# Attention sums turned to query rows: one product per head, 16 reciprocals a row, and the residual on VectorE

## The chip, the cores and the metric

One NeuronCore of a Trainium2 chip runs the whole program. The metric is the device time of one execution in microseconds (us). The engines are PE (TensorE, matrix products), DVE (VectorE), ACT (ScalarE), POOL (GpSimd) and SP (SyncE, which here issues transfers only). Each works through its own queue in order; between them they wait on counting semaphores.

## The reference, cut to what matters

```python
x = x + attention(layernorm(x), ctx, ctx, w_q, b_q, w_k, b_k, w_v, b_v, w_o, b_o)
x = x + moe(layernorm(x), gate, wg, wu, wd)

# attention: x is (32, 128, 128): 32 sequences of 128 rows; 16 heads of width 8
scores = einsum('bhqd,bhkd->bhqk', query, key) / sqrt(8)
scores = where(causal, scores, -inf)
y = einsum('bhqk,bhkd->bhqd', softmax(scores), value) @ w_o.T + b_o

# moe: 8 experts of hidden width 512, the two best of each token, weights by softmax over the two
out = sum over the two experts e of  p_e * (silu(x @ wg_e.T) * (x @ wu_e.T)) @ wd_e.T
```

## The kernel before, in words

Three stages follow each other. **Setup** (0 to about 72 us) loads x and the context in groups of four blocks (a block is one sequence of 128 rows), takes the layernorm statistics (`moments(p)`, L1114, and `inverse_root(p)` on DVE, with a square root on ACT, `root(p)`), normalises on ACT, turns on PE, projects to queries, keys and values, and stacks queries and keys by head (`stack`, L628 and L631). x comes in five parts `XP`; the inverse roots are taken over four ranges `RP`, of blocks 0-3, 4-7, 8-15 and 16-31. `moments(2)`, `moments(3)` and `moments(4)` stand before `project(0)`, `project(1)` and `project(2)` in DVE's queue. Meanwhile POOL splits the expert weights into a high and a low half (L446 to L450), in instructions of 1 to 2 us.

**Attention** (about 72 to 244 us) runs over 64 units; unit u is half of block b = u // 2, with 8 of the 16 heads. All engines go through the units in the same order:

- DVE takes the negated maximum over keys of each row of each head, `maxima(u)` (L1192), from the scores in PSUM.
- PE turns them into a row (L780), ACT copies that row (`negT`, L1027), and PE adds it to the scores, `shift(u)` (L689). PE has in the meantime written the next unit's mask (L671) and scores (L679), and this unit's scores turned, with keys on the partitions.
- ACT takes the exponential of the turned and shifted scores (`pr`, L1036).
- PE multiplies the exponentials, `pv(u)`: four products of width 8, spread with zeros to 32 rows (`vz`, filled by ACT's `spread`, L970), give the numerators (L703); four products with ones (`oz`) give the denominators, each repeated over the head's 8 rows (L706). Both have head rows on partitions and queries on columns, in the bank M0.
- After both units of a block, DVE inverts all 128 x 128 denominators, `invert(b)` (L1199), and multiplies, `norm(b)` (L1205), which gives the turned attention output oT. PE's first `pv` of the next block waits for this, since it overwrites M0.
- PE projects oT, `project_out(b)` (L715, L716), ACT copies the result to `pj` (L1005), POOL adds it to x, `residual(b)` (L489), DVE takes the second layernorm's statistics (`moments(b)`, L1212 and L1214).

Beside this runs the router work, four blocks at a time: POOL's inverse root (L496 to L508), ACT's normalised rows (L988), a turn and the logits on PE (L722, L728), choice, ranks and positions on DVE and POOL, and POOL's scatter of the rows to their expert's slots in HBM (L545). From unit 51 on DVE also builds the tables of expert tiles (L1280 to L1315), in a chain of small instructions. The order of all side work is written out by hand: functions `u_project`, `u_moments`, `u_turn` and so on (L76 to L165) say in which unit a step stands, and each engine's `aside(u)` issues what is due. In DVE's loop the order is aside(u), invert and norm of block (u - 3) // 2 if u is odd, maxima(u + 1). In PE's loop it is aside(u), the turned maxima (L780), masks and scores, shift(u), pv(u - 1).

**Experts** (about 244 to 440 us) go over 39 tiles of 256 rows, with high and low halves in 16 bits; the first 16 tiles carry the rest of the router's work in their slots (`SLOT`). A last part adds the expert outputs to x and stores it.

## Time and profile before

| what | value |
|---|---|
| time, median of 3 runs | 470.03 us (467.55 to 474.54) |
| time of the profiled execution | 467.54 us |
| its span, first to last instruction | 465.7 us |
| mean granted PE clock | 0.943 |
| PE busy | 376.2 us (81% of the span) |
| DVE busy | 353.8 us (76%) |
| ACT busy | 293.9 us (63%) |
| POOL busy | 259.8 us (56%) |

The profile shows one execution. Busy time is the sum of an engine's instructions on its rows; matrix products are pipelined and overlap each other, so that PE's busy time is not PE at its peak. A mean duration runs from an instruction's start to its end, and the next one of the same engine may begin before that. The granted clock is a share of full speed. "Idle before" is what an engine stood still ahead of a group of instructions, and the name behind the arrow is what ended most of that.

### The profile page before, as it was taken

To read this page: it belongs to the slowest core of one execution; us is meant where nothing else is said; L and a number is where in the kernel's file an instruction comes from. 1 tells how busy PE (TensorE), PEld (TensorE's weight loads), DVE (VectorE), ACT (ScalarE), POOL (GpSimd) and SP (SyncE) were. 2 spreads that over 40 slices of the span, in tenths; PEclk is the share of its full clock that TensorE was granted. 3 is DMA by queue.
4 is the path that set the end of the run, shared out by engine and by line. 5 is a ranking of instruction groups with operands and counts; after the bars stand their busy time and mean duration, and the time that the engine had idled before them with its cause. 6 is when DMAs were issued, how large, how long until landed. Compare 5 with 4: busy or idle time off the path is not lost.

```text
span 465.7 us, 18993 instructions
## 1 busy us (share of the span) xinstructions
PE 376.2 (81%) x7098; PEld 297.8 (64%) x7099; DVE 353.8 (76%) x821; ACT 293.9 (63%) x686; POOL 259.8 (56%) x374
## 2 busy tenths in 40 slices
PE   4585987999989999987878788789899899999500
PEld 2132445767768777776657677677788789899400
DVE  6896895788899898899976877777676666667236
ACT  3476875777986767766655574557667676766300
POOL 5798951215267685866563777677754435534400
PEclk9877995999999999999999999999999999999855
DMA  8576900000000011100500112222333212211078
GB/s 297 214 213 155 322 16 1 4 4 4 4 4 27 29 39 33 34 28 26 121 26 13 37 48 64 61 77 78 109 113 99 70 46 63 58 53 36 31 236 310
DMA packets 23502, 37.32 MB, mean 80 GB/s; under 512 B 3872, under 2 KB 14240, under 8 KB 23168
## 3 DMA queue, kind: packets, MB, share of 16 engines
q1 hardware_dynamic: 16192, 16.84, 12.1%
q0 software_dynamic: 6368, 17.90, 11.7%
q10 hardware_dynamic: 864, 1.48, 1.0%
q8 instruction: 56, 0.92, 0.8%
q14 instruction: 22, 0.18, 0.1%
HBM read 22.51 MB, written 14.78 MB: 80 GB/s over the span
## 4 chain that ended last, share of the span: by engine, by line
PE 39%; DVE 35%; ACT 10%; issue 8%; DMA 6%; SPq 1%; POOL 1%; ACTq 1%; DVEq 0%; POOLq 0%
DVE negx L1192 7%; DVE rden L1199 6%; DVE vz L1352 6%; PE M L703 5%; PE R L835 5%; PE R L821 4%; ACT pr L1057 4%; PE M L706 4%; PE R L823 3%; PE R L822 3%; DVE pr L1357 2%; DMA qc<-ys 2%; PE R L671 2%; DMA small<-in_small 2%; PE R L679 2%
## 5 line engine op out<-in xcount | busy, mean ns | idle before, releaser
L553 POOL DMA_INDIRECT ys<-kc,early x78 | 80.0, 1025 | 65.5 <-ACT kc L1064 47.2
L1192 DVE TENSOR_REDUCE negx<-R 128x8 bf16<-128x1024 f32 x64 | 78.0, 1219 | 16.1 <-PE R L679 15.4
L1057 ACT ACTIVATE pr<-vz 128x512 f16<-128x512 f32 x78 | 49.1, 630 | 59.8 <-DVE vz L1352 56.7
L1357 DVE TENSOR_TENSOR pr<-vz,pr 128x512 f16<-128x512 f32 x78 | 54.3, 696 | 42.7 <-ACT pr L1057 42.7
L545 POOL DMA_INDIRECT slots<-rows,posi x64 | 64.6, 1010 | 26.3 <-issue 16.8
L1036 ACT ACTIVATE pr<-R 128x1024 f32<-128x1024 f32 x64 | 65.6, 1024 | 19.0 <-PE R L689 16.6
L835 PE MATMUL R<-wdx,pr 128*128 x936 | 59.9, 221 | 8.0 <-DVE pr L1357 5.9
L703 PE MATMUL M<-pr,vz 128*32 128x128 f32 x1024 | 54.0, 282 | 11.8 <-DVE oT L1205 11.4
L1352 DVE SCALAR_TENSOR_TENSOR vz<-R,qc 128x512 f32<-128x512 f32 x78 | 53.7, 688 | 12.4 <-ACT qc L1052 10.0
L835 PEld LDWEIGHTS R<-wdx,pr 128*128 128x128 f16 x936 | 55.6, 99 | 11.2 <-issue 10.2
L706 PE MATMUL M<-pr,oz 128*32 128x128 f32 x1024 | 52.4, 275 | 0.0
L821 PE MATMUL R<-qc,wgh 128*128 128x256 f16 x156 | 42.8, 275 | 9.9 <-issue 8.0
L1052 ACT ACTIVATE qc<-R 128x512 f32<-128x512 f32 x78 | 45.9, 588 | 1.7 <-PE R L823 1.5
L823 PE MATMUL R<-qc,wgl 128*128 128x256 f16 x156 | 42.5, 273 | 0.0
L823 PE MATMUL R<-qc,wul 128*128 128x256 f16 x156 | 42.5, 273 | 0.0
L822 PE MATMUL R<-qc,wgh 128*128 128x256 f16 x156 | 42.5, 273 | 0.0
L822 PE MATMUL R<-qc,wuh 128*128 128x256 f16 x156 | 42.5, 273 | 0.0
L821 PE MATMUL R<-qc,wuh 128*128 128x256 f16 x156 | 42.5, 273 | 0.0
L703 PEld LDWEIGHTS M<-pr,vz 128*32 128x32 f32 x1024 | 25.7, 110 | 21.1 <-DVE oT L1205 16.9
L1027 ACT ACTIVATE negT<-M 128x128 bf16<-128x128 f32 x64 | 17.6, 276 | 30.2 <-PE M L780 29.9
L489 POOL TENSOR_TENSOR x<-pj,x 128x128 f32<-128x128 f32 x32 | 14.8, 462 | 34.0 <-ACT pj L1005 33.8
L1199 DVE RECIPROCAL rden<-M 128x128 f32<-128x128 f32 x32 | 30.6, 955 | 1.8 <-PE M L706 1.1
(194 smaller groups left out, 917.1 us busy)
## 6 DMA issues: line engine op xcount, KB each, us to landing
early<-slots SPq DMA_DIRECT2D x39, 132.0 KB, 2.4
qc<-ys SPq DMA_DIRECT2D x16, 256.0 KB, 4.8
slots<-wdx POOLq DMA_DIRECT2D x1, 2112.0 KB, 13.3
ctxT<-in_ctxT SPq DMA_DIRECT2D x8, 256.0 KB, 5.7
rows<-in_wgT POOLq DMA_DIRECT2D x4, 512.0 KB, 5.8
rows<-in_wuT POOLq DMA_DIRECT2D x4, 512.0 KB, 5.2
wdx<-in_wdT POOLq DMA_DIRECT2D x1, 2048.0 KB, 10.4
out<-x SPq DMA_DIRECT2D x8, 256.0 KB, 4.4
```

Source lines behind the costliest of these rows:

```text
L545: pool.indirect_dma_start(out=slots[:, :], out_offset=bass.IndirectOffsetOnAxis(ap=posi[:, ring, k, i:i + 1], axis=0), in_=rows[:, ring, i ...
L553: pool.indirect_dma_start(out=ys[:, :], out_offset=bass.IndirectOffsetOnAxis(ap=xt[:, ring, h, P:P + 1].bitcast(I32), axis=0), in_=yw[:, r ...
L703: pe.matmul(M0[32 * g:32 * g + 32, NUM], vz[:, b % VR, g, 32 * s:32 * s + 32], pr[:, half, 4 * i + g, :], start=(s == 0), stop=True, skip_ ...
L706: mm = pe.matmul(M0[32 * g:32 * g + 32, DEN], oz[:, s, :], pr[:, half, 4 * i + g, :], start=False, stop=True, skip_group_check=True)
L821: pe.matmul(dst, w_h, xth[:, par], start=True, stop=False)
L822: pe.matmul(dst, w_h, xtl[:, par], start=False, stop=False)
L823: mm = pe.matmul(dst, w_l, xth[:, par], start=False, stop=True)
L835: mm = pe.matmul(PT[:, par, th * P:th * P + P], h[:, 2 * par + c // 2, c % 2, th * P:th * P + P], w, start=(c + k + th == 0), stop=(c == F ...
L1036: act.activation(pr[:, u % 2, :, :].rearrange("p (k h) c -> p k (h c)", k=2), R[:, 2 * ((u + 2) % 3):2 * ((u + 2) % 3) + 2, :], ACT.Exp).t ...
L1057: act.activation(hidh[:, 2 * par + hf], hid[:, 2 * par + hf], ACT.Identity).then_inc(s_hh, 1)
L1192: dve.tensor_reduce(negx[:, half, 64 * half:64 * half + 64].rearrange("p (i w) -> p i w", i=2)[:, :, 0:HG], R[:, 2 * ((u + 2) % 3):2 * ((u ...
L1352: dve.scalar_tensor_tensor(hid[:, 2 * par + hf, :, :].rearrange("p c t -> p (c t)"), S[:, 2 + hf, :], HSCALE / WSCALE, sg[:, hf, :], ALU.m ...
```

## The change

The values are stored in thirds `va`: for each pair of heads 27 columns, namely 8 of the first head, a one, 9 zeros, 8 of the second head, a one. So 32 columns taken from the right place give the four column groups of a product one head's values with its column of ones, or the second head's shifted by nine rows. `pv(u)` is then two times four products instead of four times four, and the denominator of a head is one row beside its eight numerator rows. ACT copies both halves (256 columns) to `xs` (`copy_heads`), PE turns them by two transposes into M0's other half (`turn_heads`), with queries on partitions; DVE inverts 16 numbers a row and multiplies with a broadcast (`invert`, `norm`), which gives the output `ov` with queries on partitions; PE turns it once more (`turn_output`), ACT copies it to oT, and the projection stands one unit later than before. `spread` and the zero-filled `vz` and `oz` go.

In PE's loop the turned maxima now stand behind masks and scores, and pv(u - 1) ahead of shift(u). In DVE's loop invert and norm stand ahead of aside(u). The residual is added on DVE, at the head of `moments(b)`, in place of POOL. In the setup all `moments` stand before `project(0)` on DVE, one inverse root covers blocks 8 to 31, and ACT scales wq and its bias in place of DVE.

```diff
-RP = ((0, 4), (4, 8), (8, 16), (16, 32))
+RP = ((0, 4), (4, 8), (8, 32))
...
+def u_heads(b):
+    return 2 * b + 4 if b < NB - 1 else SLOT
 def u_project(b):
-    return 2 * b + 4 if b < NB - 1 else SLOT
+    return 2 * b + 5 if b < NB - 1 else SLOT + 1
...
-            def residual(b):
-                pool.wait_ge(s_pjc, b + 1)
-                pool.tensor_tensor(x[:, b, :], pj[:, b % 2, :], x[:, b, :], ALU.add).then_inc(s_x2, 1)
...
                 pe.wait_ge(s_pr, u + 1)
-                pe.wait_ge(s_vz, b + 1)
+                after(pe, s_no, b)
                 for i in range(2):
-                    s = 2 * half + i
                     for g in range(HG):
-                        pe.matmul(M0[32 * g:32 * g + 32, NUM], vz[:, b % VR, g, 32 * s:32 * s + 32], pr[:, half, 4 * i + g, :],
-                                  start=(s == 0), stop=True, skip_group_check=True)
-                    for g in range(HG):
-                        mm = pe.matmul(M0[32 * g:32 * g + 32, DEN], oz[:, s, :], pr[:, half, 4 * i + g, :],
-                                       start=False, stop=True, skip_group_check=True)
+                        at = b * BW + (2 * g + half) * PW + 9 * i
+                        mm = pe.matmul(M0[32 * g:32 * g + 32, half * P:half * P + P], va[:, at:at + 32], pr[:, half, 4 * i + g, :],
+                                       start=(i == 0), stop=True, skip_group_check=True)
                 mm.then_inc(s_pv, 1)
+            def turn_heads(b):
+                pe.wait_ge(s_xc, b + 1)
+                for half in range(2):
+                    mm = pe.transpose(turned_heads.rearrange("p (g h) r -> p g h r", h=2)[:, :, half, :],
+                                      xs[:, half * P:half * P + P], identf)
+                mm.then_inc(s_y2, 1)
+            def turn_output(b):
+                pe.wait_ge(s_no, b + 1)
+                pe.transpose(turned_output(b), ov[:, b % 2, :], identf).then_inc(s_ot, 1)
...
                 if u < NU:
+                    pe.matmul(M1[:, MAXT:MAXT + P], negx[:, u % 2, :], identb, start=True, stop=True).then_inc(s_mT, 1)
+                if u >= 1:
+                    pv(u - 1)
+                if u < NU:
                     shift(u)
-                if u >= 1:
-                    after(pe, s_no, (u - 1) // 2)
-                    pv(u - 1)
+                if u >= 2 and u % 2 == 0:
+                    turn_heads((u - 2) // 2)
...
+            def copy_heads(b):
+                act.wait_ge(s_pv, 2 * b + 2)
+                after(act, s_y2, b)
+                act.activation(xs[:], M0[:, 0:2 * P], ACT.Identity).then_inc(s_xc, 1)
...
+                if u >= 2 and u % 2 == 0:
+                    copy_heads((u - 2) // 2)
                 act.wait_ge(s_sh, u + 1)
...
             def invert(b):
-                dve.wait_ge(s_pv, 2 * b + 2)
-                dve.reciprocal(rden[:], M0[:, DEN]).then_inc(s_rd, 1)
+                dve.wait_ge(s_y2, b + 1)
+                dve.reciprocal(rden[:].rearrange("p (n i) -> p n i", i=2), byhead[:, :, :, DK]).then_inc(s_rd, 1)
             def norm(b):
                 dve.wait_ge(s_rd, b + 1)
-                after(dve, s_pj, b - 1)
-                dve.tensor_tensor(oT[:, b % 2, :], M0[:, NUM], rden[:], ALU.mult).then_inc(s_no, 1)
+                after(dve, s_ot, b - 1)
+                dve.tensor_tensor(ov[:, b % 2, :].rearrange("p (n i d) -> p n i d", i=2, d=DK), byhead[:, :, :, 0:DK],
+                                  rden[:].rearrange("p (n i) -> p n i", i=2).unsqueeze(3).to_broadcast([P, HU, 2, DK]),
+                                  ALU.mult).then_inc(s_no, 1)
             def moments(b):
                 q, i = b // 4, b % 4
+                dve.wait_ge(s_pjc, b + 1)
+                dve.tensor_tensor(x[:, b, :], pj[:, b % 2, :], x[:, b, :], ALU.add).then_inc(s_x2, 1)
                 dve.wait_ge(s_x2, b + 1)
...
             for u in range(NU):
-                aside(u)
                 if u % 2 == 1 and u >= 3:
                     invert((u - 3) // 2)
                     norm((u - 3) // 2)
+                aside(u)
                 if u + 1 < NU:
                     maxima(u + 1)
...
             moments(2)
+            moments(3)
+            moments(4)
             project(0, first=True, root=2)
-            moments(3)
             project(1)
-            moments(4)
-            project(2, root=3)
+            project(2)
```

## Rows read from the trace of the kernel before

**Rows 1.** Chain that ended last, attention loop: start us, us, engine, tile, line.

```profile
82.46 0.97 DVE rden L1199
...
203.08 0.97 DVE rden L1199
...
238.76 0.97 DVE rden L1199
```

**Rows 2.** Busy time by stage: columns in the first line.

```profile
core 0: us, PE busy (x) PEld busy (x) DVE busy (x) ACT busy (x) POOL busy (x), PEclk, DMA share, GB/s
120.00:160.00 40.00, 37.25 (x1222) 29.81 (x1220) 35.94 (x87) 31.70 (x82) 23.27 (x51) 1.00 0.06 18
```

**Rows 3.** Groups by line, 73 to 241 us: count, busy us, mean ns, idle before, releasers.

```profile
L1192 DVE TENSOR_REDUCE negx<-R 128x8 bf16<-128x1024 f32 x64 | 78.0, 1219 | 16.1 <-PE R L679 15.4
L1036 ACT ACTIVATE pr<-R 128x1024 f32<-128x1024 f32 x64 | 65.6, 1024 | 19.0 <-PE R L689 16.6
L703 PE MATMUL M<-pr,vz 128*32 128x128 f32 x1008 | 53.2, 282 | 11.8 <-DVE oT L1205 11.4 <-issue 0.2
L706 PE MATMUL M<-pr,oz 128*32 128x128 f32 x1008 | 51.6, 275 | 0.0
...
L1199 DVE RECIPROCAL rden<-M 128x128 f32<-128x128 f32 x31 | 29.6, 955 | 1.7 <-PE M L706 1.1
...
L489 POOL TENSOR_TENSOR x<-pj,x 128x128 f32<-128x128 f32 x30 | 13.9, 462 | 29.3 <-ACT pj L1005 29.1
...
L1205 DVE TENSOR_TENSOR oT<-M,rden 128x128 f32<-128x128 f32 x31 | 9.0, 291 | 1.1
...
L1005 ACT ACTIVATE pj<-M 128x128 f32<-128x128 f32 x30 | 8.1, 272 | 0.0
```

**Rows 4.** One block in order of time: start us, us, engine, line, operation.

```profile
157.93 0.39 PE L689 MATMUL R<-negT,tables 32*128 32x128 bf16 x8
158.35 1.02 ACT L1036 ACTIVATE pr<-R 128x1024 f32<-128x1024 f32 x1 [0.24 <-PE R L689]
158.54 0.29 DVE L1205 TENSOR_TENSOR oT<-M,rden 128x128 f32<-128x128 f32 x1
...
158.89 0.43 PE L703 MATMUL M<-pr,vz 128*32 128x128 f32 x8 [0.58 <-DVE oT L1205]
...
160.25 0.27 PE L722 MATMUL M<-first,rows 128*128 128x128 f32 x1
...
160.65 0.40 PE L671 MATMUL R<-tables 32*128 32x128 bf16 x16
...
161.31 1.22 DVE L1192 TENSOR_REDUCE negx<-R 128x8 bf16<-128x1024 f32 x1
...
162.57 0.96 DVE L1199 RECIPROCAL rden<-M 128x128 f32<-128x128 f32 x1
```

**Rows 5.** Setup in order of time, from POOL, DVE and PE: columns as above.

```profile
17.10 2.12 POOL L450 TENSOR_TENSOR wgl<-rows,wgh 128x1024 f16<-128x1024 f32 x1
...
17.42 1.82 DVE L1122 SCALAR_TENSOR_TENSOR nr<-mv,rstd 128x8 f32<-128x8 f32 x1
...
19.68 2.44 DVE L1125 SCALAR_TENSOR_TENSOR nm<-mv,rstd 128x8 f32<-128x8 f32 x1
...
26.64 1.64 DVE L1111 BATCH_NORM_STATS2 stats<-x 128x6 f32<-128x128 f32 x8
...
25.96 1.09 PE L628 MATMUL R<-early,stackk 32*128 32x512 f16 x4 [1.70 <-ACT qc L918]
...
45.85 0.72 PE L628 MATMUL R<-early,stackk 32*128 32x512 f16 x4
...
68.24 0.79 PE L628 MATMUL R<-early,stackk 32*128 32x512 f16 x4
```

**Rows 6.** Setup: a reciprocal of 16 columns, an ACT copy of 512.

```profile
37.51 0.25 DVE L1121 RECIPROCAL rstd<-sd 128x16 f32<-128x16 f32 x1
...
41.01 0.60 ACT L913 ACTIVATE v<-M 128x512 f32<-128x512 f32 x1
```

More of the change, by code:

```diff
@@ L33 @@
 NU = 2 * NB
-VR = 4
+PW = 27
+BW = HU * PW
 TW = 256
@@ L222, in build @@
         pr = sb("pr", [P, 2, HU, P])
-        rden = sb("rden", [P, P])
+        rden = sb("rden", [P, H])
         oT = sb("oT", [P, 2, P])
@@ L418, in _ @@
             pool.memset(scale[:], WSCALE)
-            pool.memset(oz[:], 0.0).then_inc(s_setq, 1)
-            pool.wait_ge(s_setq, 3)
-            for s in range(4):
-                ins = pool.memset(oz[:, s, DK * s:DK * s + DK], 1.0)
-            ins.then_inc(s_setq, 1)
+            pool.memset(va[:, NB * BW:], 0.0).then_inc(s_vzero, 1)
             pool.memset(pre[:], 0.0)
@@ L572, in _ @@
                             scatter(q, i)
-                for b in due(u, u_add, NB):
-                    residual(b)
                 for j in due(u, u_result, EARLY):
@@ L741, in aside @@
                 after(pe, s_pjc, before(u, u_project, NB))
+                after(pe, s_otc, before(u, u_heads, NB))
                 after(pe, s_rTc, before(u, u_turn, NB))
@@ L744, in aside @@
                 after(pe, s_rkc, before(u, u_rank, NQ))
+                for b in due(u, u_heads, NB):
+                    turn_output(b)
                 for b in due(u, u_project, NB):
@@ L755, in turn_tile @@
                 pe.wait_ge(s_xt[ring], count)
+                if isinstance(j, int) and j == 2:
+                    pe.wait_ge(s_otc, NB)
                 after(pe, s_th, j)
@@ L912, in values @@
                 act.wait_ge(s_kv, i + 1)
-                act.activation(v[:, i * GB:i * GB + GB, :], M1[:].rearrange("p (b d) -> p b d", b=GB), ACT.Identity).then_inc(s_v, 1)
+                act.activation(thirds[:, i * GB * HU:(i + 1) * GB * HU, 0:3:2, 0:DK], M1[:].rearrange("p (n i d) -> p n i d", i=2, d=DK),
+                               ACT.Identity).then_inc(s_v, 1)
             def stacked(i, w):
@@ L936, in _ @@
             act.wait_ge(s_w, 16)
+            act.activation(bqs[:], bias[:, 0:1], ACT.Identity, scale=SCORE_SCALE)
+            act.wait_ge(s_w2, 16)
+            act.activation(wq, wq, ACT.Identity, scale=SCORE_SCALE).then_inc(s_set, 1)
             keys(0)
@@ L991, in aside @@
             def aside(u):
-                projected, turned, logit, ranked = (due(u, u_project, NB), due(u, u_turn, NB), due(u, u_logits, NB),
-                                                    due(u, u_rank, NQ))
+                headed, projected, turned, logit, ranked = (
+                    due(u, u_heads, NB), due(u, u_project, NB), due(u, u_turn, NB), due(u, u_logits, NB), due(u, u_rank, NQ))
+                for b in headed:
+                    act.wait_ge(s_ot, b + 1)
                 for b in projected:
@@ L1002, in aside @@
                     act.wait_ge(s_rk, q + 1)
+                for b in headed:
+                    after(act, s_pj, b - 1)
+                    act.activation(oT[:, b % 2, :], turned_output(b), ACT.Identity).then_inc(s_otc, 1)
                 for b in projected:
@@ L1019, in rows_of @@
                     normal_rows(b)
-            act.wait_ge(s_vzero, 1)
-            for b in range(VR):
-                spread(b)
             act.wait_ge(s_wd, 16)
@@ L1028, in _ @@
                 aside(u)
-                if u % 2 == 0 and VR <= u // 2 + 2 < NB:
-                    spread(u // 2 + 2)
                 for q in due(u, u_count, NQ):
```

57 lines of the change are left out of this document (26 added, 31 removed).

## The prediction

> **What bounds the kernel now.** I read the profile in four steps. First the chain that ended last, between 82 and 241 us, the attention loop: it passes through the reciprocal rden (L1199) once in each of the 32 blocks. From the first to the 25th are 24 blocks in 120.62 us, 5.03 us a block; from there to the 31st, where vector engine DVE also builds tables, 6 blocks take 35.68 us, 5.95 each [rows 1]. Second, busy time by stage: in a plain stretch of the loop DVE is busy 35.94 us of 40, TensorE (PE) 37.25, scalar engine ACT 31.70 [rows 2]. None is full, so the period is a round trip between engines, and the next view has to show it.
>
> Third, one block in order of time [rows 4]. The odd maxima L1192 start at 161.31; the reciprocal follows 1.26 us later, at 162.57; it lasts 0.96 and the product oT begins 0.03 after it. One block earlier oT begins at 158.54, and PE, which had nothing else to do in its queue, starts the probability products L703 at 158.89 (0.35 later). The next masks L671 start at 160.65 (1.76 later: products 0.88, projection, router and the turned maxima 0.88), and the maxima of that unit start at 161.31 (0.66 later). 1.26 + 0.99 + 0.35 + 1.76 + 0.66 = 5.02: the whole period. So what is shortened between the maxima and the next masks comes off the time, as long as another round trip does not become longer.
>
> Fourth, the setup. DVE does statistics in the middle of the projections: two more groups of 8 blocks, of which one is shown (1.64 us, and as much again for its aggregation and the like makes 2.2) [rows 5]. The key stacking L628 of group 1 starts at 25.96, that of group 3 at 45.85, that of group 7 at 68.24: 9.95 us for each of the first two groups, and 5.60 for each of the later four [rows 5]. In that difference, 8.7 us, DVE, ACT and PE stand behind the inverse roots.
>
> **The change, part by part.** *Products.* Before, each unit issues two groups of four products L703 and two of L706 [rows 3]; a group's row is 0.43 long L703 [rows 4], the next begins halfway through it, so four take some 0.88 us of PE. One product of width nine that carries its own column of ones replaces each pair: 0.44 a unit, 0.88 a block saved on PE. The spreading of v on ACT goes too; 0.2 a block, off the path.
>
> *The turn.* Added a block: one ACT copy of 256 columns, two PE transposes, one more transpose, one ACT copy of 128. ACT's copy of 128 columns is 0.272 L1005 [rows 3], of 512 columns 0.60 [rows 6]: on the line between, 256 columns cost 0.38; the bounds are the two ends. A transpose is the row L722, 0.27 to its end [rows 4], and takes some 0.14 of PE's queue; bounds 0.10 to 0.27. ACT's second copy of 128 lies beside other work.
>
> *Reciprocal.* 128 columns cost 0.955 [rows 3]. Sixteen columns are the setup's L1121, 0.25 [rows 6]. From PSUM and strided, not shown: between 0.15 and 0.35; I take 0.25. The product with a broadcast stays at its 0.29 L1205 [rows 3].
>
> *Residual on DVE.* GpSimd (POOL) takes 0.462 for it L489 [rows 3]; on DVE the nearest row is L1205, 0.29, of the same size but reading PSUM. I take 0.23, bounds 0.15 to 0.46. It stands ahead of bn_stats, between the even and the odd maxima, where DVE waits for PE's scores anyway: even maxima start to odd maxima start is at least 1.94 (below), of which the maxima take 1.219 [rows 3] and residual, statistics and aggregation some 0.6. The cover is 0.1 us, and more when PE is late; without it 0.6 a block. The residual's wait for pj moves with it: on DVE it holds back the ranking and the next maxima, should ACT's copy be late. POOL loses that wait and the 0.46, and the scatters behind it in its queue start sooner; they issue no more than before.
>
> *Port.* In setup the DVE instruction L1122, two small SBUF operands, lasted 1.82 us while POOL's L450 ran from 17.10 to 19.22 [rows 5]; the next such one, L1125, lasted 2.44. The residual is an instruction of that kind. The Trainium skill, SBUF — State Buffer, section Who interferes with whom, says that a DVE instruction with two SBUF inputs and a GpSimd instruction that reads SBUF exclude each other; by that rule, the trace agrees, and it speaks against this part of the change. In the loop the large POOL instructions are few, so the sum takes 0.05 a block for it.
>
> *Order on PE.* In unit u the masks and scores come ahead of the turned maxima (0.15 earlier for DVE), the products ahead of the shift. Two waits are added: PE's two turns wait for ACT's copy, and PE's queue behind them holds the asides and the next masks; the output turn is followed one unit later by the projection. DVE's reciprocal waits for the turns, and the even products (block b+1) wait, as before, for the norm.
>
> *The new round trip*, plain block, from the even masks: masks and scores 0.46 (the 0.66 above less the last score's own 0.2), turned maxima 0.15; products at 0.61. Their results come 0.70 later (0.44, the last group's tail and the hand-over), ACT copies 0.38 and hands over in 0.06: 1.75. The shift, 0.31, is done in this time, so PE stands still 0.4. Two turns 0.28, projection 0.35: the odd masks start at 2.38. Meanwhile DVE: the turns' results at 2.36, reciprocal 0.25, product 0.29, hand-overs 0.09: norm done at 2.99, when PE is at 2.38 + 0.61 = 2.99 for the even products. Just in time. The odd masks lead to maxima 0.66 later, these last 1.22 and hand over in 0.06: 1.94, and the next even masks start. Sum 4.32. ACT's trip: shift to exponentials 0.42 157.93 to 158.35 [rows 4], exponentials 1.024 [rows 3], next products: also about 4.3, with nothing to spare.
>
> Router work comes on top. Before, a plain block is 4.80 (5.02 less some 0.22 of router work on PE) and the mean 5.03, so it costs 0.23. In the new trip PE's asides and ACT's row normalisation ahead of the heads' copy both lie on it, and DVE's ranking has less to hide behind: 0.23 to 0.55, I take 0.38. Period 4.70, saving 0.33 in each of 24 to 25 blocks: 8 us. In the table stretch DVE is the busy one; it saves 0.955 - 0.25 - 0.23 = 0.48 a block for about 6.5 blocks: 3 us. After the last unit copy, turns and one more hop stand ahead of the first expert tile: +0.5.
>
> *Setup.* The statistics of blocks 8 to 31 in one go put 4.45 us of DVE ahead of the first turned copy. The wait for them ended at 22.12 (L1125 [rows 5]); it now ends between 23 and 26 according to how POOL's instructions meet the five small ones: +1 to +4, I take +2.5. After it, the 8.7 us of excess over two groups are gone: -6.2. Context tiles and weights load at the same time and may not come faster, so I take -5, bounds -8 to 0. Scaling of wq on ACT, the memsets and the values in thirds cost nothing: ACT waits for its first keys, DVE for x; without that cover, 1 us.
>
> **Sum.** -8 - 3 + 0.5 - 5 + 1 (port contention, over 32 blocks at 0.05, less what is hidden) = -14.5. The execution profiled took 467.54 us (span 465.7 and 1.8 around it); that gives 453. The three runs' median is 470.03, 2.5 higher; runs of the changed kernel may lie as much above the sum, and the range carries it.
>
> **The rivals.** *PE and DVE gain more* (chance 0.20). If ACT's copies and the turns overlap the shift fully, the plain trip falls to 1.94 + 2.1 and the router work hides: period 4.35, 0.68 x 25 = 17, tables 3 to 4, setup 6: 441. For it: DVE's whole work a block, now 35.94/40 x 5.03 = 4.52, falls to 4.05. Against: PE's queue stands in front of the turns.
>
> *The loop hardly moves* (0.20). Router work 0.55 and late ACT copies: 4.95; then only tables, setup and 2 us: 458, and up to 465 where the setup gains nothing. For it: ACT's copy stands behind row normalisation.
>
> *Port* (0.06). By the two long rows each residual may lose up to a large POOL instruction; if the mean loss is 0.39 us and half is not covered, 32 x 0.2 = 6: 459.
>
> *Slower: ACT's copy of the heads becomes the bound* (0.09). Place: PE's queue at the turns. Copy queued behind row normalisation, output copy and negated maxima; products follow shifts, exponentials are late, and the next copy is late again. Price: once PE stands there more than 0.75 us instead of 0.4, the period is over 5.03; at 1.7 us it is 6.0, and with half of the blocks so the mean is some 5.4, +10 in the loop, nothing back in the tables, +2 in the setup: 480. Against: ACT is busy 79% only.
>
> *The change doesn't do what it says* is not open for the products and reciprocals, which are plainly fewer; it is for the statistics, if the last x parts land after 19 us; that is in the second rival.
>
> **How the numbers follow.** The forecast itself, 453, has 0.45, its own range 447 to 459. The range given, 440 to 464, takes in the first and most of the second rival and leaves out some 0.2: slower, half of the high tail, a little below. What a measurement of this kernel tells from no change is about 2%, so faster means below 460.6: all of the first (0.20), 0.43 of the forecast, 0.07 of the second and of the port rival; 0.70. Slower than 479.4 or so: 0.07; the rest, 0.23, lies within.
>
> **What would show it.** Right: the reciprocal's row at 0.2 to 0.3; residual row about 0.23; intervals of the norm at 4.7 and in the table stretch at 5.4; the setup's last stacking some 5 us earlier than 68.24; PE idle 0.4 a block ahead of the turns, released by ACT. Wrong: intervals near 5, PE waiting over 1 us for the copy, residual rows near 0.6, or the wait for the statistics ending after 26. A lower granted clock in the loop would also break it; here it is 1.00 [rows 2].

## The result, and the profile after

The change takes 461.24 us (median of 18 runs, 458.92 to 468.42) against 468.75 for the kernel before in the same comparison, ratio 0.9855 (95% interval 0.9831 to 0.9879): 6 to 8 us faster, or 1.4%, where 14.5 us were forecast, 3.1%. The interval leaves no doubt of a gain, but it is less than the 2% that the prediction asks of "faster" (below 460.6). The profiled execution took 460.38 us, span 458.3, 7.4 less than the span before. A ratio leaves out executions that were disturbed.

Eight durations by line in the change, 69 to 234 us; columns as in [rows 3]:

```profile
L1206 DVE TENSOR_REDUCE negx<-R 128x8 bf16<-128x1024 f32 x64 | 78.2, 1222 | 13.9 <-PE R L676 13.0
L1052 ACT ACTIVATE pr<-R 128x1024 f32<-128x1024 f32 x64 | 65.6, 1025 | 12.6 <-PE R L686 11.9 <-issue 0.4
L702 PE MATMUL M<-pr,va 128*32 128x128 f32 x1024 | 42.2, 283 | 1.9 <-ACT pr L1052 0.6
...
L710 PE MATMUL M<-first,xs 128*128 128x128 f32 x64 | 14.3, 306 | 5.2 <-ACT xs L985 4.5
...
L985 ACT ACTIVATE xs<-M 128x256 f32<-128x256 f32 x32 | 12.5, 391 | 2.5 <-PE M L702 2.3
...
L1219 DVE TENSOR_TENSOR ov<-M,rden 128x128 f32<-128x128 f32 x32 | 9.3, 291 | 1.3 <-DVE rden L1213 0.2
...
L1227 DVE TENSOR_TENSOR x<-pj,x 128x128 f32<-128x128 f32 x30 | 8.7, 290 | 0.0
...
L1213 DVE RECIPROCAL rden<-M 128x16 f32<-128x16 f32 x32 | 8.2, 255 | 9.0 <-PE M L710 8.5
```

The reciprocal fell from 0.955 [rows 3] to 0.255 us, 2016 recorded products L703 and L706 became 1024 L702, and DVE waits for PE's turns (8.5 us) where it waited hardly at all. Busy time by stage in the change, columns as in [rows 2]:

```profile
70.00:74.00 4.00, 3.02 (x74) 2.12 (x74) 1.63 (x3) 1.30 (x2) 0.00 (x0) 0.50 0.02 4
74.00:78.00 4.00, 3.85 (x83) 2.58 (x83) 2.37 (x2) 2.48 (x6) 0.00 (x0) 0.65 0.00 0
120.00:160.00 40.00, 37.31 (x990) 26.60 (x986) 33.64 (x100) 32.74 (x88) 22.27 (x46) 1.00 0.07 22
230.00:238.00 8.00, 6.27 (x47) 4.44 (x46) 3.46 (x13) 4.93 (x10) 0.77 (x4) 0.57 0.03 9
```

Between 120 and 160 us PE is as busy as before (37.31 against 37.25 [rows 2]), with 990 products of all kinds for 1222: the change left PE no more idle time. DVE became lighter (33.64 for 35.94), ACT heavier (32.74 for 31.70).

Where the 7.4 us of span lie, by the starts of single instructions (block 0's reciprocal is the first; a block's interval runs from one reciprocal to the next):

| stretch | before | change | difference | forecast |
|---|---|---|---|---|
| start to first maxima (setup) | 72.13 | 69.11 | -3.0 | -5 |
| first maxima to reciprocal 0 | 10.33 | 9.28 | -1.05 | in the loop |
| blocks 0 to 7, each | 4.93 | 4.63 | -2.1 in all | 4.70 |
| blocks 7 to 24 (router), each | 5.07 | 5.02 | -0.9 in all | 4.70 |
| blocks 24 to 31 (tables), each | 5.81 | 5.36 | -3.2 in all | -3 |
| reciprocal 31 to first expert tile on DVE | 1.20 | 2.91 | +1.7 | +0.5 |
| expert tiles and end | 220.7 | 221.8 | +1.1 | 0 |

Interval of undisturbed blocks without router work ("plain"): 4.77 before, 4.66 in the change, repeated to 0.01 six times. One such block of the change in order of time:

```profile
92.39 0.40 PE L668 MATMUL R<-tables 32*128 32x128 bf16 x16
...
92.95 0.23 PE L814 MATMUL M<-tables,negx 128*128 128x128 bf16 x1
93.06 1.23 DVE L1206 TENSOR_REDUCE negx<-R 128x8 bf16<-128x1024 f32 x1 [0.31 <-PE R L676]
93.11 0.65 PE L702 MATMUL M<-pr,va 128*32 128x128 f32 x16
...
93.69 0.40 PE L686 MATMUL R<-negT,tables 32*128 32x128 bf16 x8
94.01 0.34 PE L717 MATMUL M<-first,ov 128*128 128x128 f32 x1
94.12 1.02 ACT L1052 ACTIVATE pr<-R 128x1024 f32<-128x1024 f32 x1 [0.46 <-PE R L686]
94.20 0.39 DVE L1227 TENSOR_TENSOR x<-pj,x 128x128 f32<-128x128 f32 x1
94.34 0.40 PE L668 MATMUL R<-tables 32*128 32x128 bf16 x16
...
94.90 0.23 PE L814 MATMUL M<-tables,negx 128*128 128x128 bf16 x1
...
95.20 0.64 PE L702 MATMUL M<-pr,va 128*32 128x128 f32 x16
...
95.78 0.40 PE L686 MATMUL R<-negT,tables 32*128 32x128 bf16 x8
95.91 0.38 ACT L985 ACTIVATE xs<-M 128x256 f32<-128x256 f32 x1 [0.30 <-PE M L702]
...
96.35 0.44 PE L710 MATMUL M<-first,xs 128*128 128x128 f32 x2 [0.18 <-ACT xs L985]
96.62 0.22 PE L724 MATMUL M<-bobr,tables 128*128 128x128 bf16 x1
96.68 0.44 PE L725 MATMUL M<-second,oT 128*128 128x128 f32 x2
...
97.05 0.40 PE L668 MATMUL R<-tables 32*128 32x128 bf16 x16
```

From one odd masks (92.39) to the next (97.05) a chain closes: masks and scores 0.56, turned maxima 0.16, products 0.58, shift and exponentials to the next products 1.51 (93.69 to 95.20), products to turns 1.15, turns 0.27, projection 0.43. Sum 4.66. PE waits only a little in it: the products at 95.20 come 0.30 after the turned maxima where those at 93.11 come 0.16 after theirs, so 0.14 of waiting for the exponentials, and 0.18 ahead of the turns at 96.35. The sizes behind the operands, 128x32 or 32x128 (written `128*32` and `32*128`), are called the kind of a product below: the part of the array that one product takes; `128*128` is the whole array.

### The profile page after: what moved, and what is told of

Same layout as the page of the kernel before. It is cut to its first block, busy times and chain, and to the rows that moved or that the text cites. A ratio compares the mean times of both kernels' runs of the same rounds, so it can differ in the third digit from the quotient of the medians.

```text
span 458.3 us, 17308 instructions
## 1 busy us (share of the span) xinstructions
PE 376.4 (82%) x6170; PEld 282.9 (62%) x6171; DVE 333.5 (73%) x847; ACT 300.8 (66%) x719; POOL 247.2 (54%) x338
## 4 chain that ended last, share of the span: by engine, by line
PE 42%; DVE 20%; ACT 19%; issue 11%; DMA 6%; ACTq 1%; SPq 1%; POOL 0%; DVEq 0%; POOLq 0%
PE R L849 6%; DVE va L1370 5%; PE M L702 5%; PE R L835 5%; PE R L837 4%; PE R L836 4%; ACT pr L1073 4%; ACT pr L1052 4%; PE M L710 3%; DMA qc<-ys 3%; PE R L668 3%; DVE pr L1375 3%; DVE negx L1206 2%; DMA small<-in_small 2%; PE R L686 2%
## 5 line engine op out<-in xcount | busy, mean ns | idle before, releaser
L552 POOL DMA_INDIRECT ys<-kc,early x78 | 81.4, 1044 | 63.7 <-ACT kc L1080 46.8
L1073 ACT ACTIVATE pr<-va 128x512 f16<-128x512 f32 x78 | 49.1, 630 | 60.3 <-DVE va L1370 59.5
L1206 DVE TENSOR_REDUCE negx<-R 128x8 bf16<-128x1024 f32 x64 | 78.2, 1222 | 13.9 <-PE R L676 13.0
L1375 DVE TENSOR_TENSOR pr<-va,pr 128x512 f16<-128x512 f32 x78 | 54.4, 697 | 42.9 <-ACT pr L1073 42.5
L849 PE MATMUL R<-wdx,pr 128*128 x936 | 58.7, 219 | 8.0 <-DVE pr L1375 5.3
L1370 DVE SCALAR_TENSOR_TENSOR va<-R,qc 128x512 f32<-128x512 f32 x78 | 53.7, 688 | 15.3 <-ACT qc L1068 10.6
L702 PE MATMUL M<-pr,va 128*32 128x128 f32 x1024 | 42.2, 283 | 1.9 <-ACT pr L1052 0.6
L487 POOL TENSOR_TENSOR wdx<-wdx 128x512 f16<-128x512 f32 x8 | 9.3, 1157 | 45.9 <-ACT wdx L995 45.9
L668 PE MATMUL R<-tables 32*128 32x128 bf16 x1024 | 27.2, 221 | 3.9 <-DVE negx L1206 3.8
L702 PEld LDWEIGHTS M<-pr,va 128*32 128x32 f32 x1024 | 24.6, 111 | 7.7 <-ACT pr L1052 4.4
L835 PEld LDWEIGHTS R<-qc,wgh 128*128 x156 | 15.2, 98 | 19.7 <-issue 18.2
```

Of the source, the lines that this page charges most:

```text
L552: pool.indirect_dma_start(out=ys[:, :], out_offset=bass.IndirectOffsetOnAxis(ap=xt[:, ring, h, P:P + 1].bitcast(I32), axis=0), in_=yw[:, r ...
L702: mm = pe.matmul(M0[32 * g:32 * g + 32, half * P:half * P + P], va[:, at:at + 32], pr[:, half, 4 * i + g, :], start=(i == 0), stop=True, s ...
L835: pe.matmul(dst, w_h, xth[:, par], start=True, stop=False)
L849: mm = pe.matmul(PT[:, par, th * P:th * P + P], h[:, 2 * par + c // 2, c % 2, th * P:th * P + P], w, start=(c + k + th == 0), stop=(c == F ...
L1073: act.activation(hidh[:, 2 * par + hf], hid[:, 2 * par + hf], ACT.Identity).then_inc(s_hh, 1)
L1206: dve.tensor_reduce(negx[:, half, 64 * half:64 * half + 64].rearrange("p (i w) -> p i w", i=2)[:, :, 0:HG], R[:, 2 * ((u + 2) % 3):2 * ((u ...
```

## The experiments

Each ratio is to the kernel before on the same chip. "Router" and "tables" are us a block in the stretches of the table above, "plain" the interval of blocks without router work, from the one profile of each kernel.

**The order on PE put back.** In the change:

```diff
                     pe.wait_ge(s_nm, u + 1)
+                    pe.matmul(M1[:, MAXT:MAXT + P], negx[:, u % 2, :], identb, ...).then_inc(s_mT, 1)
...
                 if u < NU:
-                    pe.matmul(M1[:, MAXT:MAXT + P], ...).then_inc(s_mT, 1)
+                    shift(u)
                 if u >= 1:
                     pv(u - 1)
-                if u < NU:
-                    shift(u)
```

> The changed kernel with PE's order in a unit put back: turned maxima ahead of masks and scores, shift ahead of the products; the rest as changed. Theory A (the new order is part of the loss: the shift stands behind ACT's copy of the negated maxima after the products, 0.24 us of PE per unit in the changed trace, 57 times): gains at least 3 us, about 457 us. Theory B (the order is worth what the prediction said, 0.15 us a unit for DVE, and the bound is the amount of work in PE's queue): loses 3 to 8 us, 464 to 469.

467.16 us, ratio 0.9985 (0.9959 to 1.0011), as theory B expected: the new order is worth 0.013, 6 us, and without it the change is worth nothing. Plain blocks took 5.09 on the mean, router 5.26, tables 5.37. Its waits, 70 to 238 us (us in total, times, longest):

```profile
PE M L710 <- ACT xs L984: 15.1, 30, 0.5
```

PE's idle time at the turns, released by ACT's copy, is 15.1 us there and 4.5 in the change (row L710 above). That is 0.5 a block against 0.14. With the products ahead of the shift, PE does the shift while ACT copies.

**The residual on POOL again**, in the unit of the later projection.

```diff
-                dve.wait_ge(s_pjc, b + 1)
-                dve.tensor_tensor(x[:, b, :], pj[:, b % 2, :], x[:, b, :], ALU.add).then_inc(s_x2, 1)
...
+                for b in due(u, u_project, NB):
+                    residual(b)          # on POOL, behind the scatters
```

> The changed kernel with the residual added on POOL again, in the unit of the projection. If DVE or the shared port bounds the stretch with router work: gains 2 to 8 us. If PE's queue bounds it, DVE has room for the residual: within 1.5 us of the changed kernel, 460 to 463.

482.8 us, ratio 1.0234 (1.0169 to 1.0300), router 5.86, slower than either expectation. Its waits, 70 to 238 us (total, times, longest), and a stretch of POOL and DVE:

```profile
DVE st L1235 <- POOL x L493: 17.2, 13, 3.0
```

```profile
127.72 1.05 POOL L500 TENSOR_TENSOR seed<-var,mhalf 128x4 f32<-128x4 f32 x1
...
130.47 0.45 POOL L493 TENSOR_TENSOR x<-pj,x 128x128 f32<-128x128 f32 x1
130.95 0.29 DVE L1235 BATCH_NORM_STATS2 st<-x 128x6 f32<-128x128 f32 x1 [3.02 <-POOL x L493]
```

POOL's inverse root (127.72 to 130.47) stands ahead of the residual in its queue, and DVE stands behind it with the next maxima. With the projection one unit later, only one unit is left between it and the statistics, and in this place in POOL's queue the residual comes too late. A place ahead of the inverse root, or statistics one unit later, was not tried, so it isn't shown that the residual has to be on DVE.

**The setup put back** (`RP` in four ranges, `moments` between the projections, and ACT's roots and waits to match).

```diff
-            moments(3)
-            moments(4)
             project(0, first=True, root=2)
+            moments(3)
             project(1)
-            project(2)
+            moments(4)
+            project(2, root=3)
```

> The changed kernel with the statistics of x staged as before (three groups between the projections, four inverse roots). The trace shows 3.0 us gained at the first score maxima. If that is the setup edit's worth: 464 to 465. If the prediction's 5 us was right and a slow clock took 2 of them: 466. If the clock and the arrival of the small tables make it all: 461.

466.33 us, ratio 0.9928 (0.989 to 0.9965), first maxima at 71.12 instead of 69.11. By the ratios the setup is worth 0.0073, 3.4 us, with some 2 us either way from the two intervals. Over all profiles of this document the first maxima start at 68.9 to 71.5, median 69.3, in the thirteen kernels with the new setup, and at 70.9 to 76.6, median 71.7, in the seven with the old one: 2.4 us.

**The kernel before without its denominators' products, and with 16 reciprocals**: what the change saves, without what it adds. The three kernels leave the denominators out in whole or in part, and their attention output is wrong by it.

```diff
-                    for g in range(HG):
-                        mm = pe.matmul(M0[32 * g:32 * g + 32, DEN], oz[:, s, :], ...)
...
-                dve.reciprocal(rden[:], M0[:, DEN]).then_inc(s_rd, 1)
+                dve.reciprocal(rden[:, 0:H], M0[:, P:P + H]).then_inc(s_rd, 1)
```

> The kernel before without the denominator products (L706) and with a reciprocal of 16 of the 128 columns; the attention output is left wrong, nothing is turned. It is what the change saves on PE and DVE without what it adds. By the round trip of the prediction (0.88 on PE and 0.70 on DVE a block off a path of 5.02) the period falls to DVE's own floor or ACT's trip of 4.0 to 4.3 and the time to 438 to 445. If another resource (ACT's trip, router work) holds the loop anyway: 455 or more, and then the turns cost nothing.

> The kernel before without the denominator products alone, all 128 columns still inverted (the attention output is wrong by it). It saves 0.88 us of PE a block, of which the prediction put 0.44 on the round trip: 0.44 x 31 = 14 us at most, 455. If PE's saving is worth nothing while DVE's long reciprocal stands there: 466 to 469; then the gain of 19 us without products and reciprocals is DVE's.

> The kernel before with a reciprocal of 16 of the 128 columns alone, all products kept (the attention output is wrong by it). The denominator products alone gave 4.6 us, both together 19. If the two savings lie one behind the other on one round trip, this gives the rest, 14 to 15 us, 454. If each hides the other (two bounds close together), it gives clearly less than 14: 458 to 463.

Both: 448.97, ratio 0.9620 (0.9571 to 0.9670), plain 4.30, router 4.64. The products alone: 463.88, 0.9887 (0.9837 to 0.9936), plain 4.43, router 4.89, tables 6.12. The reciprocal alone: 458.76, 0.9808 (0.9758 to 0.9859), plain 4.66 on the mean, router 4.84, tables 5.07. All three fell short of the time that the round trip of the prediction gives (438 to 445, 455 and 454). So 0.88 us less of PE a block gives 0.34 in a plain block and 0.18 in the router stretch, and nothing beside the tables (6.12 for 5.81); the reciprocal gives 0.74 there. The two add up within their intervals: 0.0113 + 0.0192 against 0.038. Removing work without adding any is worth some 18 us. The change with the old setup (0.9928) keeps 3.4 of them: copies, turns, the output turn and the residual on DVE give back some 14, and that with the new order on PE, worth 6, already counted in.

**Is PE's queue on the path?** One group of four products more in each unit, 0.44 us a block, in the change and in the kernel before. In the change a head's numerators and denominator both double, so that its output stays; in the kernel before only the denominator does, and the output is wrong.

```diff
+                for g in range(HG):
+                    mm = pe.matmul(M0[...], va[:, at:at + 32], pr[:, half, 4 + g, :], start=False, ...)
```

> The changed kernel with one more group of four products in each unit (the second group twice; the output is wrong by it): 0.22 us of PE a unit, 0.44 a block. Theory P (PE's queue is the bound of the changed loop, in the unit that turns and, with router work, in the other too): 0.3 to 0.44 a block in full, +10 to +14 us, 471 to 475. Theory W (waits between ACT, PE and DVE bound it, with room on PE): +0 to +6.

> The kernel before with the same 0.22 us of PE more in each unit (one denominator group twice). There only the products of the even unit lie on the round trip over the reciprocal, and PE waits for DVE in between: theory P +5 to +8 us, half of what the changed kernel shows. If the two kernels lose the same, PE was the bound before as well and the change only moved work about in its queue.

Change: 470.47, ratio 1.0031 (1.0004 to 1.0058), 0.0176 or 8 us more. Plain intervals, by the reciprocal:

```profile
89.21 0.26 DVE L1217 RECIPROCAL rden<-M 128x16 f32<-128x16 f32 x1 [0.88 <-PE M L714]
...
94.31 0.26 DVE L1217 RECIPROCAL rden<-M 128x16 f32<-128x16 f32 x1 [0.87 <-PE M L714]
```

5.10 for 4.66: the 0.44 in full; router 5.33, +0.31, tables 5.50, +0.14. Before: 476.82, ratio 1.0135 (1.0075 to 1.0194), 6 us more, plain 5.21 for 4.77, the 0.44 in full too and not the half that was expected, router +0.39. Both kernels pay for products added, while products removed give back less than half: another chain stands just behind.

The third group tells one thing more. A unit of this kernel (L702 two groups, L706 the third):

```profile
97.56 0.64 PE L702 MATMUL M<-pr,va 128*32 128x128 f32 x16
98.02 0.40 PE L706 MATMUL M<-pr,va 128*32 128x128 f32 x8
98.36 0.40 PE L686 MATMUL R<-negT,tables 32*128 32x128 bf16 x8
```

The shift starts 0.80 after the first product with three groups and 0.58 with two (95.20 to 95.78 above); the medians over the loop are 0.796 and 0.578. So a group takes 0.22, and 0.14 comes on top once, between the last group and the shift.

**Is DVE on the path?** A DVE copy of 128 columns, 0.289 us, ahead of each reciprocal of the change.

```diff
+                dve.tensor_copy(scratch[:], M0[:, 2 * P:3 * P])
                 dve.reciprocal(rden[:]..., byhead[:, :, :, DK]).then_inc(s_rd, 1)
```

> The changed kernel with one more DVE instruction a block, a copy of 128 columns of PSUM ahead of the reciprocal, 0.2 to 0.3 us. If DVE and the chain to the norm have room, as PE's queue bounds the turning unit: within 2 us of 461. If that chain is on the path: +0.2 to +0.3 a block, 467 to 470.

464.33, ratio 0.9883 (0.9837 to 0.9928), 0.0028 from the change and within the intervals. Plain 4.66 and router 5.01, both as in the change; tables 5.55, +0.19. The norm has 0.3 us of room in the loop, none beside the tables. The rows of the change say the same: the norm ends at 92.74 for products at 93.11.

**Taking pieces out of the chain.** The turns behind the next unit's side work; ACT's row normalisation of one copy instead of two (which leaves the second expert's rows at zero, so that the output is wrong); the bias added to x by POOL so that PE's L724 goes; and two combinations.

```diff
-                if u >= 2 and u % 2 == 0:
-                    turn_heads((u - 2) // 2)      # now behind aside(u) of the next unit
```

> The changed kernel with the turning of the heads moved in PE's queue: behind the asides of the next unit, ahead of its wait for the maxima, so that projection and router products are issued while ACT copies. Theory C (PE's queue bounds the unit that turns: 2.71 us against 1.95 of the other, and PE stands 0.2 to 0.45 us before the turns): gains 0.2 to 0.3 us a block, 5 to 8 us, about 455. Theory D (the chain products, copy, turns, reciprocal, norm, next products bounds it): a later turn moves that chain, no gain or a loss, 461 to 466.

> The changed kernel with ACT writing one copy of the normalised rows in place of two (the second expert's rows stay zero, so half of the expert work is on zeros): 0.59 us of ACT becomes about 0.33 in each block. If ACT's row normalisation ahead of the heads' copy and of the negated maxima makes the 0.39 us that a block costs more with router work: gains 3 to 6 us, 455 to 458. If PE's queue makes it: within 1.5 us of 461.

> The changed kernel with the output bias added to x by POOL beforehand, 32 instructions of 0.46 us, so that PE issues one product less in each projection (L724, 0.10 to 0.19 us of its queue with its weights) and the splitting of the bias into halves goes. Theory P: -0.1 to -0.19 a block, 457 to 459. Theory W: no gain, 461, or a loss if POOL's additions block DVE's residual.

> The changed kernel with both earlier edits: heads turned behind the next unit's asides, and the output bias added to x by POOL. If the stretch with router work (5.02 us a block, unmoved by each edit alone) stands under two bounds that nearly coincide, PE's queue and the chain to the norm, both edits together bring it to 4.85 to 4.9 and the time to 457 to 458. If something else sets it: 5.0 again and 461 to 464.

> The same with ACT writing one of the two copies of the normalised rows (the second expert's rows stay zero). All three together take 0.1 us off PE's queue, 0.2 to 0.4 off PE's standing before the turns, and 0.26 off ACT. Coinciding bounds: 4.7 to 4.8 a block with router work, 453 to 456. Something else, such as POOL's router chain: still 4.95 or more.

| kernel | us | ratio (interval) | plain | router | tables |
|---|---|---|---|---|---|
| the change | 461.24 | 0.9855 (0.9831 to 0.9879) | 4.66 | 5.02 | 5.36 |
| turns late | 463.93 | 0.9888 (0.9841 to 0.9936) | 4.49 to 4.80 | 5.02 | 5.45 |
| one row copy | 463.13 | 0.9848 (0.9791 to 0.9906) | 4.66 | 4.99 | 5.47 |
| bias in x | 464.61 | 0.9890 (0.9843 to 0.9937) | 4.56 | 5.00 | 5.51 |
| turns late, bias in x | 459.79 | 0.9852 (0.9805 to 0.9898) | 4.6 | 4.95 | 5.47 |
| the same, one row copy | 461.00 | 0.9846 (0.9791 to 0.9901) | 4.56 | 4.92 | 5.60 |

Only the bias product's 0.10 comes off the plain block as the chain says. None differs from the change by more than its interval, and the two combinations miss the router stretch that was expected of them (4.95 for 4.85 to 4.9, 4.92 for 4.7 to 4.8).

**The projection into PE's waiting time.** The chain has one piece that could stand elsewhere: the projection, 0.43, behind the shift, where PE waits for ACT's copy.

```diff
                 if u < NU:
                     shift(u)
+                for b in due(u + 1, u_project, NB):     # with its waits, for u + 1 < NU; aside(u) keeps the last ones
+                    project_out(b)
                 if u >= 2 and u % 2 == 0:
                     turn_heads((u - 2) // 2)
```

> The changed kernel with the projection of a block moved one place forward in PE's queue: behind the shift and ahead of the two turns, where PE waits 0.18 us for ACT's copy, instead of behind the turns and ahead of the next masks. Theory A: a plain block is one closed chain over PE's queue and ACT's exponentials, masks and scores 0.56, turned maxima 0.16, products 0.58, shift and exponentials 1.51, products to turns 1.15, turns 0.27, projection 0.43, sum 4.66. With the move the products-to-turns piece becomes 0.58 + 0.32 + 0.43 = 1.33 and the last 0.43 goes: 4.41; and as the norm is then done 1.12 after the turns begin while the products stand ready at 0.99, up to 0.13 comes back: 4.41 to 4.54. Times 24 to 30 blocks: 3 to 7 us off 461, so 454 to 458, ratio near 0.975. Theory B, PE's queue is not what closes the ring and DVE or ACT hold it within 0.1 us: plain stays at 4.6 or more, 460 to 463.

> As the one before, and the router's turns, logits and ranks on PE move with it, all but the turn of the output. In the changed kernel they lengthen the stretch from the turns to the masks from 0.70 to some 1.07 us in three blocks of four, and the router stretch is 5.02 a block against 4.66. Theory A: they then stand in PE's two waits instead, 0.18 and 0.14 us, which the projection has used up in part; the router stretch falls by the 0.12 to 0.25 of the run before and by up to 0.14 more, 4.65 to 4.85: 453 to 457. Theory B, the router stretch is held by DVE's ranking before the maxima or ACT's row normalisation: it stays within 0.05 of the run before it. A third outcome, the turns are pushed back by the router's work and the norm with them: slower than the run before it.

> As the first of the three, with the bias of the projection added to x by POOL beforehand, so that PE's product with the bias rows goes (0.10 a plain block where it was tried without the move, 4.66 to 4.56). Theory A: the products-to-turns piece becomes 1.23 instead of 1.33, so 0.10 less again: plain 4.31 to 4.44. Theory B: the same as the first within 0.05. POOL has 32 instructions more, of some 0.4 us each.

464.31, ratio 0.9891 (0.9855 to 0.9928); with all side work 466.61, 0.9957 (0.9921 to 0.9993); with the bias in x 460.49, 0.9845 (0.9792 to 0.9899). The first one's plain intervals, from block 2 on, are 4.63 three times, 4.49 once and 4.88 once: theory A put 4.41 to 4.54, theory B 4.6 or more. Router 4.95, tables 5.52. With the bias in x the plain ones are 4.47 to 4.64, for 4.31 to 4.44 expected. A piece of the first one's chain that ended last (start, us, what):

```profile
107.63 0.23 PE M L710 x2
107.86 0.02 issue
107.89 0.27 DVE rden L1223
108.16 0.19 issue
108.34 0.30 DVE ov L1229
108.65 0.14 issue
108.78 0.74 PE M L702 x15
```

The turns are later, so the reciprocal (107.89) and the norm (108.34) are, and the products at 108.78 now wait for the norm. What PE gained DVE's hop took. Moving the router's work as well was the third outcome expected, slower than the move alone: router 5.12 for 4.95, with the intervals of the two ratios just overlapping. So PE's queue closes the ring of the plain block as it stands, which the added products show too, but theory A falls as a forecast of what a shorter queue brings: 454 to 458 were put, and the ratio is no better than the change's. No version beat the change by more than its interval.

**The residual alone** on DVE in the kernel before, and no longer on POOL:

```diff
+                dve.wait_ge(s_pjc, b + 1)
+                dve.tensor_tensor(x[:, b, :], pj[:, b % 2, :], x[:, b, :], ALU.add).then_inc(s_x2, 1)
```

> The kernel before with the residual on DVE alone. The prediction said 0.1 us of cover and 0.29 us of row (as measured in the changed kernel): on DVE, busy 36 of 40 us in the loop of the kernel before, it costs 0.2 us or more a block, 473 to 478. If removing POOL's late add from the way of the statistics makes up for it: 466 to 470.

469.73, ratio 1.0012 (0.9979 to 1.0044), within the second expectation: no gain and no clear loss by itself. Router 5.11 for 5.07, tables 6.29 for 5.81: the 0.29 and more in the stretch where DVE is the busy one.

## Why the prediction was wrong, by its own steps

**The step that failed: the new round trip, plain, 4.32, by its terms on PE's queue.** It measured 4.66. The course of the trip was right. By the prediction's own path, the even masks to the odd masks were put at 2.38 and measured 2.71 (94.34 to 97.05), and the odd unit, 1.94 put, took 1.95. Of the 0.33:

| term | put | measured |
|---|---|---|
| masks and scores | 0.46 | 0.56 (94.34 to 94.90) |
| turned maxima to products | 0.15 | 0.30 (94.90 to 95.20) |
| products, copy and turns | 1.42 | 1.42 (95.20 to 96.62) |
| projection | 0.35 | 0.43 (96.62 to 97.05) |

The second is PE's wait for the exponentials, which the prediction gave "nothing to spare": the odd unit's shift starts 0.58 after its products, and 0.44 was put, the products' own time. The 0.14 between is what the three groups above show, a change of the kind of product. It is the same with the other two. The scores follow the masks, of one kind, at 0.05, and the last score is followed by the turned maxima, of another kind, at 0.15: the 0.10 of the first term. The last product of the projection is followed by the masks at 0.21 in this block, and by a product of its own kind at 0.11 in router blocks: 0.10, which covers the 0.08 of the last term. A change of number format alone is not it: L725 (f32) follows L724 (bf16) at 0.06, both on the whole array. The kernel before has it too: its groups start 0.22 to 0.24 apart, and the next kind of product 0.33 after the last of them.

```profile
98.92 0.40 PE L703 MATMUL M<-pr,vz 128*32 128x128 f32 x8
99.14 0.40 PE L706 MATMUL M<-pr,oz 128*32 128x128 f32 x8
...
99.47 0.23 PE L715 MATMUL M<-bobr,tables 128*128 128x128 bf16 x1
```

The Trainium skill, TensorEngine Tiling (Array Packing), section Key Properties, says that changing the tiling mode drains TensorE; the trace agrees. No run changes the kind alone, so this is read from the spacing of rows.

Two readings beside it missed as well. PE was to stand 0.4 ahead of the turns and stands 0.18, as the shift that fills this time starts later. And the norm was to come just in time; it has 0.3 us of room.

**The saving of 0.33 a block.** It came out at 0.11 a plain block (4.77 to 4.66) and 0.05 in the router stretch (5.07 to 5.02). Blocks 0 to 7 did save 0.30 each, near the 0.33, but not by the shorter trip: the kernel before has there three intervals of 5.01 to 5.29 among four of 4.77, and the change has none; why they went was not looked at. The plain block before was put at 4.80, which held (4.77). The router surcharge of 0.38 held too, 0.36 measured, so that 4.66 + 0.36 = 5.02 and the miss in the router stretch is the term above. Added up, the loop was to save 8 us and saved 4.0 (1.05 + 2.1 + 0.9). The 4.0 that are missing are more than half of the 7.4 us that the execution lies above 453; setup (+2.0), transition (+1.2) and expert tiles (+1.1) missed too, and the port's +1, which did not come, takes some of it back. Even the 1.05 ahead of reciprocal 0 can't be put to the change, as the granted clock was low in part of that stretch in both profiles, and longer in the kernel before.

**Setup** -5, measured -3.0 on the first maxima and 3.4 by the ratios, inside its bounds. The wait for the statistics ended where it was put, between 23 and 26, at 25.90:

```profile
17.35 1.63 DVE L1128 BATCH_NORM_STATS2 stats<-x 128x6 f32<-128x128 f32 x8
...
25.72 0.18 DVE L1142 SCALAR_TENSOR_TENSOR nm<-mv,rstd 128x24 f32<-128x24 f32 x1
```

The last key stacking came at 65.22 for 68.24 [rows 5]. The first of group 1 was at 29.76 for 25.96, 3.8 late where 2.5 was put: 1.3 of the 2.0 that are missing.

**Tables** -3, measured -3.2: (5.81 - 5.36) is 0.45 a block where 0.48 was put. The reciprocal's 0.25 was 0.255.

**Residual** 0.23, measured 0.290 mean. It does not lie under a wait in the table stretch. **Port** +1 was too much: the median of the residual rows is 0.281 and the longest 0.395. The two long ones (94.20, 108.19) met POOL's L487, an instruction of 1.16 us on 512 columns (93.28 to 94.44, 107.27 to 108.43), and each ended 0.15 after it. In the kernel with the early projection two took 0.54, started 0.4 ahead of such an end. The sharing that the prediction names is real here, in the time that it costs; the meetings are few.

**Transition** +0.5, measured +1.7. PE's rows behind the last unit:

```profile
230.78 1.08 PE L702 MATMUL M<-pr,va 128*32 128x128 f32 x16 [0.64 <-ACT pr L1052]
232.36 0.69 PE L710 MATMUL M<-first,xs 128*128 128x128 f32 x2 [0.50 <-ACT xs L985]
233.64 0.39 PE L835 MATMUL R<-qc,wgh 128*128 128x256 f16 x1 [0.59 <-issue]
233.82 0.42 PE L836 MATMUL R<-qc,wgh 128*128 128x256 f16 x1
...
237.52 0.27 PE L835 MATMUL R<-qc,wgh 128*128 128x256 f16 x1
237.63 0.27 PE L836 MATMUL R<-qc,wgh 128*128 128x256 f16 x1
```

PE stood still three times, the granted clock of the stretch is 0.57, and the first tile's twelve products come 0.21 apart instead of 0.11: 1.1 us for the twelve. Before, the clock was 1.00 there. The clock and not the added hop goes with the loss, as the other profiles show: with the clock at 1.00 there, the way from reciprocal 31 to the first expert tile takes 1.26 (turns late), 1.43 (more products), 1.18 (early projection, bias in x), 1.25 (order put back) and 1.51 (residual on POOL), against the 1.20 of the kernel before. With the clock low there it takes 2.4 to 2.95 in the eight other versions of the change, also with the turns late and the bias in x (2.82). So the hop costs 0.3 at most, less than the 0.5 put, and the +1.7 is mostly the clock, a term that the prediction left out. Why the clock falls there isn't shown. It does in nine of the 14 profiles with the new turns and, for the whole hop, in one of the six others, so the change may have a part in it.

**The rivals.** "The loop hardly moves" (458, up to 465) is what happened, in its number, though by plain terms on PE's queue and not by a router surcharge of 0.55. That the time lies in the stated range of 440 to 464 owes to that rival being in it: right in number, not in cause. "PE and DVE gain more" needed the turns to hide under the shift, and PE still waited. "ACT's copy becomes the bound" is what the change does without its new order on PE, in part: there PE waits 15.1 us for the copy, and the gain is gone (0.9985). "Port" cost the two long rows and no more.

**What stays open.** What holds the router stretch near 4.95 to 5.0: taking 0.3 us of ACT work, 0.10 of PE, or moving 0.43 of PE's projection changed it by 0.1 at most, adding 0.29 to DVE's norm by nothing, adding 0.44 to PE by 0.31. Several trips, over PE and the exponentials, over copy and turns, over norm and next products, close within 0.1 to 0.2 us of each other; which one decides in which block was not separated.

## To carry to other kernels

When the period is a round trip, list every closed chain through it, not the one on top of the view, and subtract: removing 0.88 us of PE and 0.70 of DVE a block was worth 18 us by itself, but what the change adds (copy, turns, one more hop, the residual) sat on the same chains and took 14 back. Take a term of PE's queue from start to start of neighbouring groups, with the change of kind of product in it, and not from a group's own length. A move that makes room in one engine's queue must be checked against the hop that follows (here reciprocal and norm) before it is counted.

## What the runs showed of the hardware

- **A change of the kind of product costs PE 0.10 to 0.14 us** beyond the spacing of products of one kind: 0.14 from products to shift (0.80 for three groups, 0.58 for two), 0.11 in the kernel before (0.33 less 0.22), 0.10 from scores to the turned maxima (0.15 against 0.05) and from the projection to the masks (0.21 against 0.11). A change of number format alone shows none of it (0.06).
- **The granted clock falls to 0.50 (1.2 GHz) at the start of the loop**, in every profile; in the change, DVE was busy 3.90 and PE 1.94 of the 4 us before (66 to 70). In the change it is back by 78 us, in the kernel before by 82, in the one with the early projection only after 90, where two intervals took 7.07 and 5.63 instead of 4.6. So first segments of single profiles shouldn't be compared. Over the runs of one kernel it shows in the mean clock: the change took 458.92 us at 0.953 and 464.19 at 0.928. On a straight line through the runs that each ratio uses, at 0.94 the change takes 461.4, early projection 461.8, with bias 461.5, bias alone 461.6; the medians of these four differ mostly by the clock. Turns late stays at 464.0, all side work moved at 465.7.
- **The clock can fall between two stages too**: 0.57 from 230 to 238 us in the change, and the hop to the first expert tile takes 2.9 us instead of 1.2.
- **A DVE addition of two SBUF operands that meets a large POOL instruction ends 0.15 us after it**, whatever it needed itself (0.28): rows of 0.39, 0.40 and twice 0.54.
- **A reciprocal on DVE costs some 6 ns a column**, read from PSUM: 0.955 us for 128 columns and 0.255 for 16, so 0.70 for 112.
